# Attention with alternating banks for the fourth unit's scores, and scores issued ahead of the last exponentials

### What does this kernel compute?

```python
q = (x @ Wq.T + bq).reshape(B, L, H, D)        # H = 16, D = 16
k = (ctx @ Wk.T + bk).reshape(B, L, H, D)
v = (ctx @ Wv.T + bv).reshape(B, L, H, D)
scores = einsum("bqhd,bkhd->bhqk", q, k) * D ** -0.5
out = einsum("bhqk,bkhd->bqhd", softmax(masked(scores)), v)
x = x + out.reshape(B, L, E) @ Wo.T + bo
```

### What was edited?

Unit 3's scores lie in bank 3 in the first half step and bank 4 in the second. Transposed probabilities of units 0 and 1 go to banks 0 and 1, where their own scores were; those of units 2 and 3 go, one after the other, to the bank in which unit 3's scores were. The maxima have a buffer for each half. A block of scores waits for the copies of units 0 and 1 and the exponentials of unit 2 of the half before, no longer for the exponentials of unit 3. Units 2 and 3 are transposed after the next block of scores, with a projection between; units 0 and 1 between and around the two halves of the next projection, with the products by V moved there. The input's transpose moves from bank 6 to bank 7 and is made right behind the first block of scores, into double-buffered high and low parts. On ScalarE, VectorE and GpSimd the order of the steps follows; the start of a stage has its projections in another order too.

```diff
-        neg_max = sb("neg_max", [P, UNITS, UH])
+        neg_max = sb("neg_max", [P, 2, UNITS, UH])
...
-        score_bank = [S.bank[u].rearrange("p (h k) -> p h k", h=UH) for u in range(UNITS)]
-        pT_ps = [S.bank[n].rearrange("p (h k) -> p h k", h=UH) for n in (4, 0, 4, 4)]
+        score_bank = [[S.bank[n].rearrange("p (h k) -> p h k", h=UH) for n in (0, 1, 2, 3 + s)] for s in range(2)]
+        pT_ps = [[S.bank[n].rearrange("p (h k) -> p h k", h=UH) for n in (0, 1, 3 + s, 3 + s)] for s in range(2)]
         o_ps = S.bank[5].rearrange("p (z m q) -> p z m q", z=2, m=KT)
-        nT_ps, k_ps = (S.bank[6].rearrange("p (k t) -> p k t", k=KT) for _ in range(2))
+        k_ps, nT_late, nT_second = (S.bank[n].rearrange("p (k t) -> p k t", k=KT) for n in (6, 7, 4))
+        nT_ps = lambda p: nT_second if is_(p, 1) else nT_late
...
-                    wait(pe, v_ready, p)
+                    if is_(p, 2) or is_(p, 3):
+                        pe.wait_ge(q_ready, p - 1)
+                    wait(pe, x_done, p - 3)
...
-                        pe.wait_ge(nlo_ready, p + 1)
+                        pe.wait_ge(nlo_ready, p + 1 if is_(p, 0) or is_(p, NP - 1) else p + 2)
...
-                            if start:
+                            if start and u < UNITS - 2:
+                                wait(pe, pT_ready, UP * p + UNITS * (s - 1) + u + 1)
+                            if start and u == UNITS - 2:
                                 wait(pe, exp_done, UP * p + UNITS * (s - 1) + u + 1)
-                            if start and u == 0:
-                                wait(pe, pT_ready, UP * p + UNITS * (s - 1) + 2)
-                            pe.matmul(score_bank[u], q16[at, :], k16[at, :].unsqueeze(1).broadcast_to([32, UH, P]),
+                            pe.matmul(score_bank[s][u], q16[at, :], k16[at, :].unsqueeze(1).broadcast_to([32, UH, P]),
                                       start=start, stop=True, skip_group_check=not start)
...
                 def turn_p(p, k):
-                    wait(pe, exp_done, UP * p + k + 1)
-                    if k % UNITS != 1:
-                        wait(pe, pT_ready, UP * p + k - (k % UNITS == 2))
+                    s, u = divmod(k, UNITS)
+                    wait(pe, exp_done, UP * p + UNITS * s + (u + 1 if u < 2 else UNITS))
+                    if u == UNITS - 1:
+                        wait(pe, pT_ready, UP * p + k)
                     for i in range(UH):
-                        last = pe.transpose(pT_ps[k % UNITS][:, i, :], probs[:, k % UNITS, i, :], S.ident[:])
+                        last = pe.transpose(pT_ps[s][u][:, i, :], probs[:, k % UNITS, i, :], S.ident[:])
...
                         score(p, b, s)
+                        if s == 0 and more(p, 2):
+                            turn_n(p + 2)
                         if exists:
-                            turn_p(before[0], before[2] - 1)
+                            turn_p(before[0], before[2] - 2)
                         if s == 0 and more(p, 1):
                             project_v(p + 1, 1 - b)
                         if s == 1 and more(p, 2):
                             project_k(p + 2, b)
                         if exists:
-                            for u in range(UNITS, 0, -1):
-                                times_v(before[0], before[1], before[2] - u)
-                        turn_p(p, UNITS * s)
-                        if exists:
-                            turn_recip(before[0], before[2] // UNITS - 1)
+                            turn_p(before[0], before[2] - 1)
                         for half in range(2):
+                            if half:
+                                turn_p(p, UNITS * s)
+                                if exists:
+                                    for u in range(UNITS, 0, -1):
+                                        times_v(before[0], before[1], before[2] - u)
+                                turn_p(p, UNITS * s + 1)
+                                if exists:
+                                    turn_recip(before[0], before[2] // UNITS - 1)
                             if s == 0 and more(p, 1):
-                                project_q(p + 1, half)
+                                project_q(p + 1, 1 - b, half)
                             if s == 1 and not is_(p, 0):
                                 project_o(p - 1, half)
-                        turn_p(p, UNITS * s + 1)
-                        turn_p(p, UNITS * s + 2)
-                        if s == 0 and more(p, 2):
-                            turn_n(p + 2)
...
                 def step(p, b):
+                    if more(p, 1) and not is_(p, 0):
+                        keep_k(p + 1, 1 - b)
                     if more(p, 2):
+                        round_n(p + 2, b)
                         round_c(p + 2, b)
                     for u in range(UNITS):
                         exps(p, u)
                     if more(p, 1):
                         keep_q(p + 1)
-                    if more(p, 2):
-                        round_n(p + 2)
-                    for u in range(UNITS):
-                        exps(p, UNITS + u)
-                    if more(p, 2):
-                        keep_k(p + 2, b)
                     if more(p, 3):
                         if first and is_(p, 1):
                             act.wait_ge(late_ready, 1)
                         if is_(p, HEAD - 1 if first else NP - 4):
                             act.wait_ge(late_ready, 2 if first else 1)
                         norm(p + 3)
+                    for u in range(UNITS):
+                        exps(p, UNITS + u)
...
+                        if s == 0 and not (is_(p, 0) or is_(p, 1)):
+                            residual(p - 2)
                         row_max(p, UNITS * s)
                         if exists:
-                            keep_p(before[0], UNITS * before[1] + UNITS - 1)
-                        for u in range(1, UNITS):
-                            row_max(p, UNITS * s + u)
+                            invert(*before)
+                            keep_p(before[0], UNITS * before[1] + 2)
+                        if s == 0 and more(p, 2):
+                            rest_n(p + 2, b)
+                        row_max(p, UNITS * s + 1)
+                        if exists:
+                            keep_p(before[0], UNITS * before[1] + 3)
+                        row_max(p, UNITS * s + 2)
+                        if s == 1 and not (is_(p, 0) or is_(p, 1)):
+                            stats(p - 2)
                         keep_p(p, UNITS * s)
+                        row_max(p, UNITS * s + 3)
+                        keep_p(p, UNITS * s + 1)
                         if exists:
                             keep_o(*before)
                         if s == 0 and more(p, 1):
                             keep_v(p + 1, 1 - b)
-                        if first and s == 1 and isinstance(p, int) and p < HEAD:
-                            measure(3 * p + 1)
-                        keep_p(p, UNITS * s + 1)
-                        keep_p(p, UNITS * s + 2)
-                        if first and isinstance(p, int) and p < HEAD:
+                        if extra:
+                            if s == 1:
+                                measure(3 * p + 1)
                             measure(3 * p + 2 * s)
-                        if s == 1 and not is_(p, 0):
-                            residual(p - 1)
-                        invert(p, s)
-                        if s == 0 and not (is_(p, 0) or is_(p, 1)):
-                            stats(p - 2)
-                        if s == 0 and more(p, 2):
-                            rest_n(p + 2)
...
                 def step(p, b):
+                    if not is_(p, 0):
+                        normalize(p - 1, 0)
+                        spread(p - 1, 1)
                     if more(p, 2):
                         rest_c(p + 2, b)
                     add_bo(p)
...
                     spread(p, 0)
                     if more(p, 1):
                         split_q(p + 1)
-                    normalize(p, 0)
-                    spread(p, 1)
```

More of the change, by code:

```diff
@@ L382, in attention @@
         ctx_in = sb("ctx_in", [P, 2, KT * 2 * P])
-        nT = [sb("nT_hi", [P, KT, 2 * P], F32R), sb("nT_lo", [P, KT, 2 * P], F32R)]
+        nT = [sb("nT_hi", [P, 2, KT, 2 * P], F32R), sb("nT_lo", [P, 2, KT, 2 * P], F32R)]
         cT = [sb("cT_hi", [P, 2, KT, 2 * P], F32R), sb("cT_lo", [P, 2, KT, 2 * P], F32R)]
@@ L419, in attention @@
         pieces = attention_pieces(S, W)
-        BY_ORDER = (1, 2, 0, 3)
+        BY_ORDER = (1, 0, 2, 3)
         more = lambda p, ahead: not any(is_(p, NP - 1 - d) for d in range(ahead))
@@ L474, in turn_n @@
                     wait(pe, n_ready, p + 1)
-                    wait(pe, v_ready, p)
+                    if is_(p, 2) or is_(p, 3):
+                        pe.wait_ge(q_ready, p - 1)
+                    wait(pe, x_done, p - 3)
```

(86 more changed lines are left out.)

2 lines of the change are left out of this document (1 added, 1 removed).

### Where does the old version spend its time?

One profiled execution on the slowest core, in us unless ns is written; L12 is line 12 of the kernel. 1 busy time (PEld: TensorE's weight loads), 2 busy tenths in 40 slices (PEclk: granted clock), 3 DMA queues, 4 the chain that ended last, 5 costly groups with the idle time before them and its releaser, 6 DMA issues. The chain is left out here.

```text
span 2931.2 us, 79261 instructions
## 1 busy us (share of the span) xinstructions
PE 2762.8 (94%) x26816; PEld 2555.9 (87%) x26816; DVE 2245.6 (77%) x6196; ACT 1858.9 (63%) x6875; POOL 1583.8 (54%) x1816
## 2 busy tenths in 40 slices
PE   6999999889999999998899999999989999999957
PEld 5888888689999999997899999999988888888446
DVE  6988888877777777776877777777768888888735
ACT  5889999755555555555544444444449999998535
POOL 3666666567777777776322222222225666665666
PEclk9999999999999999999999999999999999999979
DMA  6000000010000000000100000000010000000245
GB/s 229 17 19 16 18 15 15 2 64 12 11 11 11 11 11 11 11 11 15 35 11 12 14 11 11 11 11 11 4 48 16 17 17 16 18 15 5 95 153 161
DMA packets 56479, 88.30 MB, mean 30 GB/s; under 512 B 6958, under 2 KB 42799, under 8 KB 55472
## 3 DMA queue, kind: packets, MB, share of 16 engines
q1 hardware_dynamic: 48848, 66.97, 7.4%
q0 software_dynamic: 6528, 16.92, 1.6%
q10 hardware_dynamic: 864, 1.84, 0.2%
HBM read 58.28 MB, written 28.48 MB: 30 GB/s over the span
## 5 line engine op out<-in xcount | busy, mean ns | idle before, releaser
L679 ACT ACTIVATE L_probs<-bank,L_neg_max 128x128 f32<-128x128 f32 x2048 | 718.6, 404 | 115.9 <-DVE L_neg_max L764 111.3
L679 ACT ACTIVATION_READ_ACCUMULATOR L_probs<-bank,L_neg_max 128x1 f32 x2048 | 499.9, 244 | 0.0
L770 DVE COPY L_probsT<-bank 128x512 f32<-128x512 f32 x512 | 341.6, 686 | 109.5 <-PE bank L549 107.8
L1900 ACT ACTIVATE M_inter<-bank 128x512 f32<-128x512 f32 x256 | 153.3, 599 | 385.3 <-PE bank L69 385.3
L67 PE MATMUL bank<-W_hi,M_nT_hi 128*128 128x384 f32 (+1 forms) x1024 | 364.2, 356 | 9.3 <-DVE M_qkv L1484 4.4
L764 DVE TENSOR_REDUCE L_neg_max<-bank 128x4 f32<-128x512 f32 x512 | 327.7, 682 | 29.7 <-PE bank L539 29.6
L68 PE MATMUL bank<-W_hi,M_nT_lo 128*128 128x384 f32 (+1 forms) x1024 | 346.7, 339 | 0.0
L69 PE MATMUL bank<-W_lo,M_nT_hi 128*128 128x384 f32 (+1 forms) x1024 | 345.8, 338 | 0.0
L1967 DVE TENSOR_TENSOR M_inter_lo<-M_inter,M_inter_hi 128x512 fp32r<-128x512 f32 x256 | 185.0, 723 | 177.0 <-ACT M_inter_hi L1901 172.2
L549 PE MATMUL bank<-constants,L_probs 128*128 128x128 f32 x2048 | 303.5, 280 | 12.8 <-ACT L_probs L679 10.8
L67 PE MATMUL bank<-W_hi,M_inter_hi 128*128 128x256 f32 x1024 | 290.7, 284 | 5.7 <-DVE M_inter_lo L1967 3.2
(11 more groups left out here) (339 smaller groups left out, 8991.8 us busy)
## 6 DMA issues: line engine op xcount, KB each, us to landing
L_ctx_in<-in_ctx SPq DMA_DIRECT2D x64, 256.0 KB, 2.6
M_tile<-M_sorted SPq DMA_DIRECT2D x72, 130.0 KB, 2.7
x_all<-in_x SPq DMA_DIRECT2D x8, 1024.0 KB, 10.2
raw_weights<-in_weights SPq DMA_DIRECT2D x2, 4096.0 KB, 14.9
hs<-M_hs SPq DMA_DIRECT2D x64, 128.0 KB, 1.7
M_hs<-hs SPq DMA_DIRECT2D x31, 256.0 KB, 2.7
raw_weights<-in_weights SPq DMA_DIRECT2D x1, 2048.0 KB, 7.9
M_sorted<-M_fill SPq DMA_DIRECT2D x12, 130.0 KB, 2.5
```

Source lines behind the costliest of these rows:

```text
L679: last = act.activation(probs[:, k % UNITS, i, :], score_bank[u][:, i, :], ACT.Exp, bias=neg_max[:, u, i:i + 1], scale=-1.0, accum_out=sum ...
L770: dve.tensor_copy(probsT[:, k % UNITS], pT_ps[k % UNITS]).then_inc(pT_ready, 1)
L1900: act.activation(inter[:, e % 2], up_bank[e % 2], ACT.Gelu).then_inc(M.inter_ready, 1)
```

### What were the times without the change?

| what | value |
|---|---|
| median of three runs | 2934.24 us |
| profiled execution, its own time | 2933.05 us |
| its span in the profile | 2931.2 us |
| TensorE matmul busy | 2762.8 us (94%) |
| VectorE busy | 2245.6 us (77%) |
| ScalarE busy | 1858.9 us (63%) |
| GpSimd busy | 1583.8 us (54%) |
| exponentials, ACTIVATE, 2048 | 718.6 us |
| their accumulator reads, 2048 | 499.9 us |
| copies of transposed probabilities, 512 | 341.6 us |
| row maxima, 512 | 327.7 us |

### Faster or slower?

The kernel now needs 1.1% less time.

The changed kernel took 2902.49 us (median of 4 runs, 2900.4 to 2904.59) against 2934.3 us for the kernel before (median of 4 as well): ratio 0.9891, 95% interval 0.9879 to 0.9904, 31.8 us less. The profiled executions have spans of 2902.8 and 2931.2 us, 28.4 us apart, which the next rows take apart. They are 3.4 us closer than the medians, since the profiled execution of the changed kernel was the slowest of its four (2904.59 us).

The account below looks back on a forecast made before the run. It took the seam between score blocks as the bound, with TensorE having little slack. TensorE's waits of 0.35 us and perhaps 0.2 of start-up, less VectorE's part, gave 0.35 a pair, 64 times: 22 us, hence 2912 us, range 2885 to 2935.

Parts of the forecast that it names:

- the series of scores, maximum and exponential: At a seam between score blocks these follow in series; ScalarE idles 1.35 us in one seam of each pair, awaiting the maximum.
- little slack: Mid-stage, TensorE has 15.85 us of work in a pair of 16.20 us, but waits at each seam between score blocks.
- TensorE as the new limit: In the attention stages after the change, TensorE becomes the limit; ScalarE, with 14.76 us of work a pair, can't be.
- Statistics and remainder in front of the first maximum: At the seam, the maximum that ScalarE awaits for 1.35 us itself starts behind VectorE's statistics and remainder.
- ScalarE's idle time would nearly vanish: ScalarE's idle 1.35 us in one seam of each pair should nearly vanish, as scores run during the fourth unit's exponentials.
- VectorE gives part back: VectorE's in-order work between second-half score blocks fills an estimated 7.6 to 7.9 of 8.1 us, returning part of the gain.
- The sum: Over both attention stages: an estimated 0.35 us gained a pair, 64 times, 22 us.
- 0.35 us of TensorE's waits: TensorE's waits in the attention stages, about 0.35 us a pair, go.
- an estimated 0.2 of its start-up: Part of TensorE's start-up after waits goes too, perhaps 0.2 us.
- the row at 304.39: ScalarE row taken as the fourth unit's exponentials, 1.39 us from 304.39 to 305.78, during which the next scores would run.
- window of 16.20 us: Profile window in the middle of an attention stage, taken as one pair, with 15.85 us of TensorE work.
- The other side: Chained copies between TensorE and VectorE delay scores 0.2 us a half, giving about 2950 us; slower by over 0.2%: chance 0.12.

### Why was the prediction right, and where it was off?

The forecast was 2912 us, faster, in a range of 2885 to 2935; 2902.5 was measured.

**The main cause.** In both kernels a block of scores begins with its masks (eight matmuls); call the place between two blocks a seam. The kernel before ran at the pace of a loop over three engines: 5.5 us of exponentials on ScalarE, then 2.5 to 2.8 us over masks, scores and first maximum to the next ones, twice a pair of sequences, 16.30 us. The change cuts it open by giving the fourth unit's scores a bank of their own in each half, so that they needn't wait for its exponentials, and by copying unit 1's transposed probabilities well ahead. A pair in the middle of a stage then took 15.93 us, and the two stages, from first to last masks, 12.4 and 13.8 us less. Putting the wait for the fourth unit's exponentials back alone brought the kernel to 3003.2 us, 101 more, making unit 1's transpose late again alone to 2992.9, 90 more. These are more than the gain because the rest of the new order counts on both. What either would bring by itself in the old order was not run.

**What bounded the kernel before: half right.** The prediction named the series of scores, maximum and exponential, but also took TensorE to have little slack, since its row was busy for 15.85 us of 16.20. Leaving 0.48 us a pair of its work out of the kernel before changed nothing (ratio 0.9995, 0.9986 to 1.0004). The row stayed as busy as before, 391.8 of 400 us against 390.8, since waits inside a group of matmuls count as busy: the masks now started early and took 0.81 us to the scores instead of 0.45, held until the last exponential was done. The Trainium skill has a sentence on this in "Perfetto Trace Analysis", section "Identifying the Most-Contended Engine": the busy share of matmuls doesn't tell how close a kernel is to its limit. This case agrees: TensorE's row was full, 400.0 of 400 us, at 15.93 us a pair and at 15.66.

**TensorE as the new limit: right in part.** The prediction said that TensorE would set the pace after the change. The same 0.48 us a pair, 31 us in all, left out of the changed kernel brought it to 2888.1 us, 14 less: about half. VectorE's order alone doesn't account for the other half: with the statistics moved out of the way, the same cut brought 12 us (2875.4 against 2887.7). In that run ScalarE's row is full, 384.6 of 400 us busy and 15.4 waiting for the input's transpose; that it takes the rest is read from the row and not shown.

**Statistics and remainder in front of the first maximum: not the cause.** The prediction read ScalarE's idle 1.35 us as partly VectorE's doing, because the statistics and the low part ("remainder") of the next input stood in front of the maximum. With half of the statistics left out the kernel before took 2930.2 us against 2931.2 (ratio 0.9996, 0.9987 to 1.0005), no difference. The remainder was in front in both; compared with the seam where it isn't, it can have held the maximum for 0.12 us at most. By the rows the rest of the idle time is the way over masks and scores.

**ScalarE's idle time would nearly vanish: not so.** Of 1.36 us a pair 0.93 stay (0.59 for the input's transpose, 0.34 for a maximum), because the pace is now set elsewhere. With the statistics moved the 0.34 go too. That ScalarE wouldn't be the new limit was right for this change.

**VectorE gives part back: right.** The prediction put VectorE's chain of maxima, copies and statistics in the second half at 7.6 to 7.9 of 8.1 us, and took some of the gain off for it. In the changed kernel the chain, from the start of the masks to the end of the copy for which the next masks wait, takes 7.78 us (2421.91 to 2429.69), and the next masks start after 7.61 and are held. Moving the statistics forward in that half, from 2.34 to 0.59 us behind the start of the second maximum and into a gap, with no work changed, brought 2886.1 us, 16.4 less than the changed kernel (15.0 in the stages), and 15.66 us a pair: 0.27 us a pair were lost to their place.

**The sum: right in the middle of the stages, short in the whole.** It took 0.35 us of TensorE's waits and an estimated 0.2 of its start-up, gave an unnamed part back for VectorE and came to 0.35 us a pair; the 0.2 rested on no row, and no run isolates it. Measured in the middle of a stage are 0.37 us a pair, of 0.64 that there are without the loss to VectorE's order. That the parts come out so close is in part luck, as TensorE's waits of 0.35 us weren't the limit that they were taken for. 64 times 0.35 is 22 us; the stages gave 26.2, of which 64 times 0.37 is 23.7, and the rest falls to their first and last pairs. What was not in the sum at all: the first scores come 6.4 us sooner. In the kernel before, the second K projection waited for the remainder of the second pair's input, because both used bank 6, and VectorE had the gates to finish first. With only that wait put back, the first masks came at 36.0 us instead of 31.1, but the last ones of the two stages only 2.7 and 2.2 us later, and the kernel took 2905.1 us; so most of the term is real, and not all of it reaches the end. Against it stand 0.9 us between the stages and 3.3 behind the last scores, also not in the sum. Together that is 28.4 us, the difference of the profiled executions; the other 3.4 us of the 31.8 are spread between runs.

**Two readings.** The prediction took the row at 304.39 as the fourth unit's exponentials; it is the start of the first unit's, right behind the idle time. The length, 1.39 us, serves for either: in the changed kernel the fourth unit takes 1.39 us as well (2413.20 to 2414.59). And its window of 16.20 us is 0.1 us short of a pair, which takes 16.30.

**The other side** was a chain of copies between TensorE and VectorE in the new order that would lengthen each half. The chain is real: without the projection between two transposes into the same bank the kernel took 3026.7 us, and with the fourth unit's transpose moved behind half a projection and VectorE's order changed to suit 2920.1. The order as changed keeps clear of it, with the 0.27 us a pair above as its price.

### What carries over to other kernels?

When an engine's row is almost full, take some work off it and time that before calling it the limit: 31 us taken from TensorE were worth 0 in one order and 14 in the next. Follow a suspected loop link by link (exponentials, masks, scores, maximum, exponentials) and ask of each what it waited for; that the links add up to the period is no proof, because stretches on one engine always do. A cut in such a loop needs a buffer, and in the order chosen here it needed two waits of the seam gone: with either of them put back the kernel was slower than before the change. Then look for work that stands between an idle gap and the operation others wait for: moving two small statistics 1.8 us forward was worth another 15 to 16 us, half of what the whole change had brought.

### What did the runs show that I had not expected?

TensorE's idle time at the start cost more than itself. In the kernel before it stood still for 4.61 us, and then worked at half the clock (the first matmul behind the idle time; then TensorE alone: start:end, us, busy (count), granted clock, DMA share, GB/s):

```profile
34.63 0.55 PE L67 MATMUL bank<-L_cT_hi,W_hi 128*128 128x256 f32 x1 [4.61 <-DVE L_nT_lo L745]
```

```profile
34.60:37.40 2.80, 2.77 (x12) 0.50 1.10 355
```

At a granted clock of 0.50, 1.2 GHz, twelve projection matmuls took 2.8 us; in the changed kernel the same twelve, with only 0.63 us of idle time before them, ran at 2.4 GHz in 1.6:

```profile
29.40:31.00 1.60, 1.54 (x12) 1.00 1.08 353
```

So 1.2 of the 6.4 us by which the first scores come sooner are the clock. With the wait ahead of this projection put back the clock was at 0.50 again (33.5 to 36.0 us). The Trainium skill, "TensorE: Matmul & The Clock Gate", section "What's actually happening", has these same two levels, the lower one after idle time; the trace agrees.

A stall inside a group of matmuls shows nowhere as idle time: in the changed kernel the mask block held by the late copy has no releaser on its row, only 0.90 us where its neighbour has 0.67. It was found from the distances of starts.
